# Expert stage: the down projection and half of gate and up as three products of high and low parts

### Which function is being tuned?

```python
def _clamped_swiglu(x, wg, wu, wd):
    g = jnp.clip(x @ wg.T, -ALPHA, ALPHA)
    u = jnp.clip(x @ wu.T, -ALPHA, ALPHA)
    return jax.nn.silu(g) * u @ wd.T
...
def body(acc, xs):
    wg, wu, wd, p = xs
    return (acc + p[:, None] * _clamped_swiglu(flat, wg, wu, wd), None)
out, _ = jax.lax.scan(body, jnp.zeros_like(flat), (gate_w, up_w, down_w, probs.T))
```

### What does the change do?

Down and two of the four chunks of gate and up are computed as high times high, high times low and low times high, in float32r. ScalarE rounds the weights, rows and activations to their high parts, and VectorE subtracts these from the float32 values to make the low parts. Each slot splits its own weights, also where the expert is that of the slot before: 128x1024 elements for down and 128x1024 for gate and up. The first two chunks stay float32. The diff, cut (the kernel's start does the same steps for slots 0 and 1):

```diff
 ...
-        xT = [sb(f"xT{n}", [128, KC, 128]) for n in range(2)]
+        xT = [sb(f"xT{n}", [128, WHOLE, 128]) for n in range(2)]
         gc = sb("gc", [128, FF])
         uc = sb("uc", [128, FF])
         sil = sb("sil", [128, FF])
         act_ = sb("act", [128, FF])
-        actT = sb("actT", [128, FC, 128])
+        ah, al = sb("ah", [128, FC, 128], fr), sb("al", [128, FC, 128], fr)
+        wgh = [sb(f"wgh{n}", [128, SPLIT * 2 * FF], fr) for n in range(2)]
+        wgl = [sb(f"wgl{n}", [128, SPLIT * 2 * FF], fr) for n in range(2)]
+        xh = [sb(f"xh{n}", [128, SPLIT, 128], fr) for n in range(2)]
+        xl = [sb(f"xl{n}", [128, SPLIT, 128], fr) for n in range(2)]
+        wdh = [sb(f"wdh{n}", [128, FC * DM], fr) for n in range(2)]
+        wdl = [sb(f"wdl{n}", [128, FC * DM], fr) for n in range(2)]
         ys = [sb(f"ys{n}", [128, DM]) for n in range(UN)]
         pb = lambda name: ctx.enter_context(nc.psum_tensor("ex_" + name, [128, 512], f32))
-        tx, ta = pb("tx"), pb("ta")
+        tx, txs, ta = pb("tx"), pb("txs"), pb("ta")
         gu = [pb(f"gu{n}") for n in range(2)]
         yb = [pb(f"y{n}") for n in range(2)]
 ...
@@ -1666,7 +1676,11 @@
                     pe.wait_ge(tx_taken, count)
                     pe.sem_inc(pe_turn, 1)
-                    for kc in range(KC):
+                    for kc in range(WHOLE, KC):
+                        last = nc.tensor.transpose(txs[:, 128 * (kc - WHOLE):128 * (kc - WHOLE) + 128],
+                                                   xg[n % 4][:, 128 * kc:128 * kc + 128], ident[:])
+                    last.then_inc(txs_full, 1)
+                    for kc in range(WHOLE):
                         last = nc.tensor.transpose(tx[:, 128 * kc:128 * kc + 128], xg[n % 4][:, 128 * kc:128 * kc + 128], ident[:])
                     last.then_inc(tx_full, 1)
@@ -1674,32 +1688,40 @@
                     buf = pe.value_load(slot_info[0:1, bass.ds(slot * 4 + 2, 1)], min_val=0, max_val=WBUF - 1)
                     return pe.snap(buf * WCOLS)
-                def gate_up(n, base, chunks):
-                    for kc in chunks:
-                        last = M(gu[n % 2][:], xT[n % 2][:, kc, :], wt[:, bass.ds(base + kc * 2 * FF, 2 * FF)],
-                                 start=(kc == 0), stop=(kc == KC - 1))
-                    if kc == KC - 1:
-                        last.then_inc(gu_full, 1)
+                def gate_up_whole(n, base, count):
+                    pe.wait_ge(xw_ready, count)
+                    pe.sem_inc(pe_turn, 1)
+                    for kc in range(WHOLE):
+                        M(gu[n % 2][:], xT[n % 2][:, kc, :], wt[:, bass.ds(base + kc * 2 * FF, 2 * FF)],
+                          start=(kc == 0), stop=False)
+                def gate_up_split(n, count):
+                    pe.wait_ge(tx_taken, count + TX_SEED)
+                    pe.wait_ge(wgl_ready, count)
+                    pe.sem_inc(pe_turn, 1)
+                    for kc in range(SPLIT):
+                        for x_, w_ in ((xh, wgh), (xh, wgl), (xl, wgh)):
+                            last = M(gu[n % 2][:], x_[n % 2][:, kc, :], w_[n % 2][:, kc * 2 * FF:(kc + 1) * 2 * FF],
+                                     start=False, stop=(kc == SPLIT - 1 and x_ is xl))
+                    last.then_inc(gu_full, 1)
 ...
                 with pe.Fori(0, ITERS) as it:
                     with used(pe, it):
-                        base = weights(it * UN)
                         for n in range(UN):
                             s = it * UN + n
                             nxt = weights(s + 1)
                             pe.wait_ge(w_ready[(n + 1) % UN], (it + (n + 1) // UN) * 16 + 16)
                             pe.wait_ge(gu_taken, s + 1)
-                            pe.wait_ge(tx_taken, s + 4)
-                            gate_up(n + 1, nxt, range(KC // 2))
+                            gate_up_whole(n + 1, nxt, s + 2)
                             pe.wait_ge(act_ready, s + 1)
                             pe.wait_ge(ta_taken, s + 1)
@@ -1707,16 +1729,17 @@
                             for c in range(FC):
                                 last = nc.tensor.transpose(ta[:, 128 * c:128 * c + 128], act_[:, 128 * c:128 * c + 128], ident[:])
                             last.then_inc(ta_full, 1)
-                            gate_up(n + 1, nxt, range(KC // 2, KC))
+                            gate_up_split(n + 1, s + 2)
                             pe.wait_ge(gathered[(n + 2) % 4], (it + (n + 2) // 4) * 16 + 16)
                             transpose_rows(n + 2, s + 4)
                             pe.wait_ge(ta_taken, s + 2)
+                            pe.wait_ge(wdl_ready, s + 1)
                             pe.wait_ge(y_ready, s + 1)
                             for c in range(FC):
-                                last = M(yb[n % 2][:], actT[:, c, :], wt[:, bass.ds(base + KC * 2 * FF + c * DM, DM)],
-                                         start=(c == 0), stop=(c == FC - 1))
+                                for a_, w_ in ((ah, wdh), (ah, wdl), (al, wdh)):
+                                    last = M(yb[n % 2][:], a_[:, c, :], w_[n % 2][:, c * DM:(c + 1) * DM],
+                                             start=(c == 0 and a_ is ah and w_ is wdh), stop=(c == FC - 1 and a_ is al))
                             last.then_inc(y_full, 1)
-                            base = nxt
             @block.scalar
             def _(act):
@@ -1725,6 +1748,27 @@
                 act.sem_inc(y_ready, Y_SEED)
                 act.sem_inc(sent, SENT_SEED)
+                def round_down(n, it):
+                    buf = act.value_load(slot_info[0:1, bass.ds((it * UN + n) * 4 + 2, 1)], min_val=0, max_val=WBUF - 1)
+                    base = act.snap(buf * WCOLS)
+                    act.wait_ge(w_ready[n % UN], (it + n // UN) * 16 + 16)
+                    act.wait_ge(y_full, it * UN + n - 1 + W_SEED)
+                    A.copy(wdh[n % 2][:], wt[:, bass.ds(base + KC * 2 * FF, FC * DM)]).then_inc(wdh_ready, 1)
+                def round_gate_up(n, it):
+                    buf = act.value_load(slot_info[0:1, bass.ds((it * UN + n) * 4 + 2, 1)], min_val=0, max_val=WBUF - 1)
+                    base = act.snap(buf * WCOLS)
+                    act.wait_ge(w_ready[n % UN], (it + n // UN) * 16 + 16)
+                    if n >= 2:
+                        act.wait_ge(gu_full, it * UN + n - 1)
+                    A.copy(wgh[n % 2][:], wt[:, bass.ds(base + WHOLE * 2 * FF, SPLIT * 2 * FF)]).then_inc(wgh_ready, 1)
+                def round_rows(n, count):
+                    act.wait_ge(txs_full, count)
+                    A.copy(xh[n % 2][:].rearrange("p k t -> p (k t)"), txs[:, 0:128 * SPLIT]).then_inc(xh_ready, 1)
 ...
+                round_gate_up(0, 0)
+                round_rows(0, 1)
+                round_gate_up(1, 0)
+                round_down(0, 0)
                 with act.Fori(0, ITERS) as it:
                     with used(act, it):
                         for n in range(UN):
                             s = it * UN + n
+                            round_rows(n + 1, s + 2)
                             silu(n, s)
                             if n > 0:
                                 scale_rows(n - 1, s - 1)
                             act.wait_ge(ta_full, s + 1)
-                            A.copy(actT[:].rearrange("p c t -> p (c t)"), ta[:, 0:FF]).then_inc(ta_taken, 1)
+                            A.copy(ah[:].rearrange("p c t -> p (c t)"), ta[:, 0:FF]).then_inc(ah_ready, 1)
+                            round_down(n + 1, it)
+                            round_gate_up(n + 2, it)
                         scale_rows(UN - 1, it * UN + UN - 1)
 ...
                 def take_rows(n, count):
                     dve.wait_ge(tx_full, count)
-                    V.tensor_copy(xT[n % 2][:].rearrange("p k t -> p (k t)"), tx[:]).then_inc(tx_taken, 1)
+                    V.tensor_copy(xT[n % 2][:].rearrange("p k t -> p (k t)"), tx[:, 0:128 * WHOLE]).then_inc(xw_ready, 1)
+                def rest_of_rows(n, count):
+                    dve.wait_ge(xh_ready, count)
+                    V.tensor_tensor(xl[n % 2][:].rearrange("p k t -> p (k t)"), txs[:, 0:128 * SPLIT],
+                                    xh[n % 2][:].rearrange("p k t -> p (k t)").bitcast(f32), ALU.subtract).then_inc(tx_taken, 1)
+                def rest_of_gate_up(n, it):
+                    buf = dve.value_load(slot_info[0:1, bass.ds((it * UN + n) * 4 + 2, 1)], min_val=0, max_val=WBUF - 1)
+                    base = dve.snap(buf * WCOLS)
+                    dve.wait_ge(wgh_ready, it * UN + n + 1)
+                    V.tensor_tensor(wgl[n % 2][:], wt[:, bass.ds(base + WHOLE * 2 * FF, SPLIT * 2 * FF)],
+                                    wgh[n % 2][:].bitcast(f32), ALU.subtract).then_inc(wgl_ready, 1)
+                def rest_of_down(n, it):
```

(27 more changed lines are left out.)

### What does the profiler show before the change?

The page is one execution under the profiler, slowest core; times in us unless marked ns, Lnnn a source line. Parts: engine busy times, 40 slices in busy tenths (PEclk is TensorE's granted clock), DMA queues, the critical chain, the costliest instruction groups (busy, mean ns, idle before and its releaser), DMA issues. The chain is left out here.

```text
span 1198.4 us, 19604 instructions
## 1 busy us (share of the span) xinstructions
PE 984.1 (82%) x4768; PEld 564.3 (47%) x4786; DVE 594.2 (50%) x1624; ACT 314.3 (26%) x600; POOL 385.7 (32%) x550
## 2 busy tenths in 40 slices
PE   0544437999999997588987799999999999999994
PEld 0343437676676653333434344444444444444441
DVE  8999962666666553619894222222232223222230
ACT  2011112444454333141032122222222222222221
POOL 0000012233332110100055355455455555555544
PEclk9767658899999988698999899999999999999997
DMA  4033322222222110100141557767786887766683
GB/s 160 1 71 71 78 63 53 56 56 56 55 56 56 30 29 2 63 19 1 74 150 71 178 134 204 195 153 185 186 257 141 247 246 186 200 143 143 150 285 72
DMA packets 59409, 137.07 MB, mean 114 GB/s; under 512 B 23344, under 2 KB 25008, under 8 KB 54592
## 3 DMA queue, kind: packets, MB, share of 16 engines
q1 hardware_dynamic: 40064, 89.35, 22.5%
q0 software_dynamic: 19296, 47.10, 20.0%
HBM read 176.21 MB, written 35.70 MB: 177 GB/s over the span
## 5 line engine op out<-in xcount | busy, mean ns | idle before, releaser
L1679 PE MATMUL ex_gu<-ex_wt,ex_xT 128*128 x680 | 324.1, 599 | 17.6 <-issue 16.5
L1755 DVE COPY ex_xT<-ex_tx 128x512 f32<-128x512 f32 x85 | 58.8, 692 | 316.2 <-PE ex_tx L1670 316.2
L1679 PEld LDWEIGHTS ex_gu<-ex_wt,ex_xT 128*128 128x128 f32 x680 | 121.8, 192 | 147.9 <-issue 147.9
L1814 POOL DMA_INDIRECT out_dram<-ex_ys,ex_sidx x84 | 134.5, 1601 | 176.0 <-ACT ex_ys L1736 109.2
L1716 PE MATMUL ex_y<-ex_wt,ex_actT 128*128 x336 | 158.1, 593 | 0.0
L861 DVE CUSTOM_DVE_ANT_0 at_masked<-at_S,at_mask 128x129 f32<-128x129 f32 (+1 forms) x256 | 80.7, 352 | 68.9 <-PE at_S L547 68.6
L1781 POOL DMA_INDIRECT ex_xg<-x_rows,ex_gidx x90 | 90.5, 1006 | 73.5 <-POOL ex_gidx L1778 71.4
L337 PE MATMUL ssm_ps<-ssm_v,ssm_q 64*64 64x64 f32 x1024 | 50.4, 287 | 63.3 <-DVEq L299 63.3
L1730 ACT ACTIVATE ex_sil<-ex_gc 128x256 f32<-128x256 f32 x84 | 35.0, 417 | 209.5 <-DVE ex_gc L1766 202.6
L1736 ACT ACTIVATE ex_ys<-ex_y,ex_share 128x512 f32<-128x512 f32 x84 | 57.7, 687 | 89.1 <-PE ex_y L1716 89.1
L337 PEld LDWEIGHTS ssm_ps<-ssm_v,ssm_q 64*64 64x64 f32 x1024 | 49.1, 195 | 65.3 <-DVEq L299 65.3
(11 more groups left out here) (294 smaller groups left out, 1627.3 us busy)
## 6 DMA issues: line engine op xcount, KB each, us to landing
ex_wt<-in_wexp_dram SPq DMA_DIRECT2D x89, 1536.0 KB
at_QS<-at_qh SPq DMA_DIRECT2D x64, 128.0 KB, 2.3
x_rows<-rt_xa SPq DMA_DIRECT2D x16, 272.0 KB
at_QS<-at_ql SPq DMA_DIRECT2D x32, 128.0 KB, 2.3
out_dram<-H SPq DMA_DIRECT2D x16, 256.0 KB
ssm_rows<-ssm_c SPq DMA_DIRECT2D x7, 512.0 KB, 3.8
H<-ssm_rows SPq DMA_DIRECT2D x14, 256.0 KB
at_watt<-in_watt_dram SPq DMA_DIRECT2D x1, 1536.0 KB, 8.4
```

The costliest lines, as they stand in the source:

```text
L1679: last = M(gu[n % 2][:], xT[n % 2][:, kc, :], wt[:, bass.ds(base + kc * 2 * FF, 2 * FF)], start=(kc == 0), stop=(kc == KC - 1))
L1755: V.tensor_copy(xT[n % 2][:].rearrange("p k t -> p (k t)"), tx[:]).then_inc(tx_taken, 1)
L1814: P.indirect_dma_start(T["acc"], bass.IndirectOffsetOnAxis(ap=sidx[n][:], axis=0), ys[n][:], None, compute_op=ALU.add).then_inc(scattered[ ...
```

### What were the times without the change?

| | before |
|---|---|
| median of three runs | 1196.8 us |
| profiled execution, its span | 1200.14 us, 1198.4 us |
| 900 to 950 us: PE, PEld, DVE, ACT, POOL busy | 48.64, 23.53, 14.40, 11.81, 26.85 us |
| 900 to 950 us: granted TensorE clock, DMA share | 1.00, 0.76 |
| whole span: PE, DVE, ACT, POOL busy | 984.1, 594.2, 314.3, 385.7 us |

### Faster or slower?

The kernel now needs 12.5% more time.

The changed kernel took 1347.65 us (median of four runs, 1342.58 to 1350.16) against 1197.37 us for the kernel before (median of four runs, one more than above): 1.1251 times the time, 95% interval 1.1216 to 1.1287. The profiled execution took 1348.48 us, its span was 1346.7 us.

A forecast was written before the change was run, and what follows sets the result against it. The prediction took the circle of VectorE, ScalarE and the transposes, about 6.7 us a slot, as the bound: 0.9 us more over 84 slots is 76 us, plus some 3 us for first splits, giving 1276 us, between 1240 and 1325.

The forecast's parts named there:

- VectorE's line replaces TensorE as what sets the pace: Expert loop: VectorE's work and waits, in a circle of about 6.7 us a slot, outlast TensorE's 5.0 to 5.3 us.
- The waits inside the line: VectorE's waits each slot: 0.2 us for SiLU, about 1.1 us for the activation's high part, about 0.5 us for down's cast.
- the circle of VectorE, ScalarE and the transposes: Expert loop: dependent work and waits through these engines, about 6.7 us a slot, longer than TensorE's work.
- The clock: TensorE's granted clock in the expert loop: read as 1.00 before the change; the forecast had no term for a drop.
- TensorE's saving: Expert loop: four of six products become three float32r products each, taking TensorE from 5.81 to about 5.0 to 5.3 us a slot.
- the case that VectorE's work hides: Expert loop: subtractions hide behind TensorE, waits overlapping; TensorE's 5.0 us a slot holds, about 1130 us; chance of faster 0.06.

### Why the direction was right and the size too small

**The main cause.** The prediction was 1276 us, between 1240 and 1325, with a chance of 0.92 for slower; measured were 1347.65 us. The loss is VectorE's splitting of the weights, 128x2048 elements a slot. The two subtractions that make the low parts (1.23 and 1.22 us) stand in VectorE's in-order line between the low part of one slot's activation and the copy of the next rows, and TensorE can't start the next gate and up without that copy: it waited 1.9 us a slot for it. With these subtractions left out of the loop (all slots then multiply with low parts made once), and every cast and product kept, the kernel took 1191.5 us instead of 1347.65: the whole loss of 150 us. With only the one for gate and up left out it took 1224.68 us, 123 us less. Its length in 84 slots is 103 us; it cost more because the waiting that it causes also lowers TensorE's clock. Against a run with the clock held up, see below, it is 92 us.

**VectorE's line replaces TensorE as what sets the pace: right.** The prediction counted 5.0 us of VectorE work and about 1.8 us of waits a slot (6.8 us together, of which it went on with 6.7), against 5.0 to 5.3 us for TensorE. VectorE was busy for only 30.33 of 50 us in the loop, less than TensorE's 37.67, and still set the time, since its waits lie in the same line. The low parts measured 1227 and 1222 ns, the price (1222 ns) taken from an earlier stage. The Trainium skill, "VectorE: DVE Perf Modes", in the section on the TRN2 errata, gives (N+151)/0.96 ns for a float32 addition of two tensors; an estimate from it for 1024 columns is 1224 ns, and the trace agrees.

**The waits inside the line: too small, the first step that failed.** The prediction put about 1.1 us between the activation and its low part, and about 0.5 us from there until the cast of the down weights is done. In one slot at the full clock they measured 1.41 and 1.07 us (1.64 and 1.19 us on average, slots at the lower clock included). The first is longer since TensorE transposes the activation only behind the float32 half of gate and up, which starts late and takes 1.98 us (in that slot the activation was ready at 1065.84 and its transposes began at 1066.43); the prediction had let the transposes follow the activation at once. With the next rows copied ahead of the low parts, which puts that half out of the way, they began 0.16 us behind the activation and the wait was 1.00 us. In the second, 0.33 us pass on ScalarE between the cast of the activation and that of the weights, with only the loads of the weights' address and waits that were already met in between, and 0.15 us between the end of the cast and the start of the subtraction; the prediction had left no time for either. So the waits came to 2.7 us and not 1.8, while the work came to 4.6 us and not 5.0, since VectorE's operations overlap a little at their ends: the circle of VectorE, ScalarE and the transposes took 7.46 us in that slot, not 6.7. The mean slot at the full clock became 1.44 us longer than before (7.48 us against 6.04, with the clock held up) and not 0.9 us: 121 us instead of 76.

**The clock: left out, the second step.** TensorE's waits of about 2 us brought the granted clock down to 0.79 to 0.81 in 21 of 70 slots; 1.00 is the upper level of 2.4 GHz, the lower is 1.2 GHz. With four products on constant data put into the wait, the clock stayed at 1.00 and the kernel took 1316.78 us, 31 us less. So 121 us of the loss are VectorE's line and 31 us the clock that follows from it; together they are the 150 us within 2. The predicted range ended at 1325 us, which holds the line alone and not the line with the clock. The Trainium skill, "TensorE: Matmul & The Clock Gate", in the section "HAM oscillation — how this bites in real kernels", tells of a kernel whose waits for DMA throw TensorE back to the lower clock in every round of its loop. Here it was waits for VectorE, and 21 of 70 slots.

**Which wait ends the line is not one thing.** Copying the next rows ahead of the low parts took the float32 half of gate and up out of the line and gained only 6.5 us: VectorE then waited 1.06 us for the transposes of the rows. Casting the down weights a slot ahead gained 29 us of an expected 92: VectorE then waited 0.43 us for the other cast and 0.46 us on issue. With no casts of weights at all it was 1265.28 us, still 68 us over before. No single wait was the lever; the length of the in-order line stayed.

**TensorE's saving: overrated.** The prediction named about 1130 us for the case that VectorE's work hides. With the subtractions of the weights left out the kernel took 1191.5 us, 5 us under the kernel before. Inside a turn the slot fell from 5.81 to about 5.4 us, with TensorE busy throughout, but at the turn's edge it grew from 6.7 to 7.4 us. At the one edge followed in the trace, the cast of the next rows stands behind ScalarE's scaling of the last result, and VectorE waited 2.74 us for it; no run put that cast first. So the change had almost nothing to win in this order of work.

### What carries over to other kernels?

Cheaper products paid for with work on an engine that already sits in a circle with TensorE have to be counted along that engine's in-order line, its waits for the others included: VectorE set the pace here at 61% busy. A wait that is removed by a new order or another buffer is worth only its distance to the next wait in the same line. Less work in the line is worth about its length (92 of 103 us for the first subtraction left out, with the clock at 1.00 on both sides) until another engine sets the pace (33 us for the second). And where TensorE begins to wait, add a term for its clock, here 31 of 150 us, and look at the edges of the loop, where an engine's order in the code holds back what the next turn needs.

### What did the runs show of the hardware?

Work can shorten a kernel by holding the clock: four more products a slot took 31 us off, with VectorE's work and order as they were.

GpSimd's copy of a slot's row numbers, 128x1, took 185 ns before and 754 ns after on average (760 to 1150 us), and 185 ns again with VectorE's subtractions of the weights left out. The lines of the kernel after, and of the run without the subtractions:

```profile
L1860 POOL COPY ex_gidx<-slot_rows 128x1 uint32 x50 | 37.7, 754 | 5.2
```

```profile
L1861 POOL COPY ex_gidx<-slot_rows 128x1 uint32 x66 | 12.2, 185 | 7.2
```

So a VectorE operation of 1.2 us delays GpSimd, though here off the path. Two of these copies in the kernel after, the first begun 0.01 us behind a subtraction (1068.75, 1.23 us), the second beside none:

```profile
1068.76 1.25 POOL L1860 COPY ex_gidx<-slot_rows 128x1 uint32 x1
...
1076.23 0.19 POOL L1860 COPY ex_gidx<-slot_rows 128x1 uint32 x1
```

Of the 50 copies behind the mean of 754 ns, the 28 that met a subtraction took 1.20 us on average and ended 0.04 us behind its end (26 of them) or 0.14 us (two); the 22 that met none took 0.19 us. In the run without the subtractions, 44 copies ran beside VectorE operations that read PSUM, where TensorE leaves its results, and took 0.19 us as well. The Trainium skill, "SBUF — State Buffer", in the section "SBUF: two separate sides", says that a VectorE operation with two inputs in SBUF and a GpSimd operation that reads SBUF share a port pair, which the first to start holds for its whole instruction. The copies here agree: both inputs of the subtractions lie in SBUF, and a copy that meets one ends just behind it.

Between a ScalarE or VectorE operation and a next one whose address is read from a table of slots, mostly 0.33 to 0.5 us of issue showed before ScalarE's cast and before VectorE's first subtraction where no other wait covered it (some 0.2 to 0.4 us before the second one). That the address load is what takes this time was argued from what lies between and not tried by itself.
